# A graph-attention stage: table of h in four parts, index codes and sources moved into the convolution before, a ring of eight one-hots, and the loop over longer lists in groups of four

### What is the reference?

```python
h = (x_flat @ W_gat).reshape(M, HEADS, NUM_EXPERTS)          # M = 16384 in the reference's setup
a_src = (h * att_src).sum(-1); a_dst = (h * att_dst).sum(-1)
e = leaky_relu(a_src[src] + a_dst[dst], negative_slope=0.2)  # 262144 edges and the loops
ee = exp(e - segment_max(e, dst)[dst])
alpha = ee / (segment_sum(ee, dst)[dst] + 1e-16)
agg = segment_sum(h[src] * alpha[:, :, None], dst) + b_gat
scores = layernorm(agg) ...                                  # then top 2 of 4 experts and a gated MLP
```

### Which lines change?

`h` is made in four parts of 16 columns for two of 32: the first two inside the convolution's groups 9 and 13/14, the third amid the last norms, the fourth at the stage's start. `sources_vector` takes the place that the first half of h had in the convolution; `near_codes` goes between the norms. The one-hot ring has 8 columns for 6, so that DVE writes a pair's one-hots four pairs ahead; only the tails of the ring are zeroed, and the bias moves to a buffer of its own. Scans and windows start six pairs earlier (SCAN 14 for 20, OPEN 18 for 24). The loop over longer lists goes in groups of four windows, 12 rounds with one condition and one nested in it for 24 rounds with two, and GpSimd's wait for the last fixed window's messages moves into it. The stores of the tables come ahead of the next stage's weights.

```diff
-MORE = (NW - FIXED + 1) // 2
+GROUPS = (NW - FIXED + 3) // 4
...
-        hot_words = near_weights(6 * 192)
+        hot_words = near_weights(8 * 192)
...
         def graph_h_tensor(pe, i):
-            for t in range(16 * i, 16 * i + 16):
+            for t in range(8 * i, 8 * i + 8):
...
         def each_block(eng, body):
             used = blocks_in_use(eng)
-            with eng.Fori(0, MORE) as i:
-                for b in range(2):
-                    with eng.If(i < used[b]):
+            with eng.Fori(0, GROUPS) as i:
+                with eng.If(i < used[0]):
+                    for b in range(3):
                         body(i, b)
+                    with eng.If(i < used[1]):
+                        body(i, 3)
             return used
...
-        SCAN, OPEN, STEP = 20, 24, 7
+        WIDE = 20
+        SCAN, OPEN, STEP = 14, 18, 7
...
+        def near_floor(v, link):
+            link(v.memset(hot[:, :, 2 * P + 32:3 * P], 0.0))
             link(v.tensor_scalar(near_bias..., -1.0, -FLOOR, ALU.add, ALU.mult))
...
-            link(v.memset(hot_words, 0.0))
...
         def near_hot(v, q):
-            if q >= 3:
-                v.wait_ge(S("near_t"), 2 * (q - 2))
-            k = 2 * q % 6
+            if q >= 4:
+                v.wait_ge(S("near_t"), 2 * (q - 3))
+            k = 2 * q % 8
...
-                    if n + 3 < PAIRS:
-                        near_hot(v, n + 3)
+                    if n + 4 < PAIRS:
+                        near_hot(v, n + 4)
...
         def graph_pool(g):
             for T in range(NT):
                 if T == HNT:
                     g.wait_ge(*done(2))
                     g.iota(col_iota, ...).then_inc(S("col_iota"), 1)
-                    g.wait_ge(S("s3_tok"), 2)
+                if T % QNT == 0:
+                    g.wait_ge(S("s3_tok"), T // QNT + 1)
                     g.sem_inc(S("s3_pool_go"), 1)
...
                 gather_far(n)
-            g.wait_ge(S("s3_msg"), FIXED)
-            g.sem_inc(S("s3_pool_go"), 1)
...
             weights(3)
+            graph_tables(sp)
             weights(4)
...
-                        graph_h_vector(v, link, 1)
-                        near_table(v, link)
-                        sources_vector(v, link)
-                        near_codes(v, link)
+                        graph_h_vector(v, link, 2)
+                        near_table(v, link, 0)
+                        graph_h_vector(v, link, 3)
+                        near_table(v, link, 1)
+                        near_floor(v, link)
                         graph_vector(v, link)
...
-                    conv_vector(v, link, 2, lambda g: ends_vector(v, link) if g == 4 else places_vector(v, link) if g == 9 else None, lambda t: graph_h_vector(v, link, 0) if t == 7 else None)
+                    def between(g):
+                        if g == 4:
+                            ends_vector(v, link)
+                        if g == 9:
+                            places_vector(v, link)
+                            graph_h_vector(v, link, 0)
+                        if g == 14:
+                            graph_h_vector(v, link, 1)
+                    conv_vector(v, link, 2, between, lambda t: sources_vector(v, link) if t == 7 else None, lambda: near_codes(v, link))
```

More of the change, by code:

```diff
@@ L230, in program @@
         spec_n = spare(NT)
-        limits = spare(FIXED + 2 * MORE)
-        list_w = spare(FIXED + 2 * MORE)
+        limits = spare(FIXED + 4 * GROUPS)
+        list_w = spare(FIXED + 4 * GROUPS)
         list_r = spare(8)
@@ L298, in program @@
         near_tab = near_weights(3 * 2 * 256).bitcast(BF16).rearrange("p (i b n) -> p i b n", i=3, b=B)
-        hot_words = near_weights(6 * 192)
-        hot = hot_words.bitcast(BF16).rearrange("p (k n) -> p k n", k=6)
-        near_bias = near_weights(256).bitcast(BF16)
+        hot_words = near_weights(8 * 192)
+        hot = hot_words.bitcast(BF16).rearrange("p (k n) -> p k n", k=8)
         with region() as r:
             src_i = sb("src_i", [P, EPP + 2 * WIN], I32, r)
+            near_bias = sb("near_bias", [P, 512], BF16, r)
             list_rows = sb("list_rows", [P, P], BF16, r)
@@ L349, in program @@
         HNT = NT // 2
+        QNT = NT // 4
         near = cut(8192, FIXED * NEAR, ROW)
@@ L903, in image_vector, with conv_tensor @@
             v.tensor_copy(image_place(st, 0, 1, n), image_rows(n_pair, 1, n)).then_inc(S("img_up"), 1)
-        def conv_tensor(pe, st, weights, between=None):
+        def conv_tensor(pe, st, weights, between=None, late=None):
             p = conv_pad(st)
@@ L955, in conv_tensor @@
                 ln_var(pe, st + 1, 7)
+                if late is not None:
+                    late()
                 ln_back(pe, st + 1, 6)
@@ L969, in conv_scalar, with conv_vector @@
                 ln_root(a, st + 1, n)
-        def conv_vector(v, link, st, between=None, after=None):
+        def conv_vector(v, link, st, between=None, after=None, late=None):
             count = at(st, "conv_add")
@@ L1494, in by_image @@
         def by_image(ap):
-            return ap.rearrange("p (b h t) -> p h b t", b=B, h=2)
+            return ap.rearrange("p (b h t) -> p h b t", b=B, h=4)
         def by_half(ap):
-            return ap.rearrange("p (h b t) -> p h b t", b=B, h=2)
+            return ap.rearrange("p (h b t) -> p h b t", b=B, h=4)
         def graph_h_tensor(pe, i):
             pe.wait_ge(*weights_in(3))
-            for t in range(16 * i, 16 * i + 16):
+            for t in range(8 * i, 8 * i + 8):
                 pe.wait_ge(S("chan"), at(3, "chan") + t // 4 + 1)
-                m = nc.tensor.matmul(bank[4 + i][:, (t % 16) * 32:(t % 16) * 32 + 32], n_pair[:, t * P:(t + 1) * P], W[3, "w_gat"], start=True, stop=True)
+                m = nc.tensor.matmul(bank[4 + i % 2][:, (t % 8) * 32:(t % 8) * 32 + 32], n_pair[:, t * P:(t + 1) * P], W[3, "w_gat"], start=True, stop=True)
             m.then_inc(S("s3_turned_t"), 1)
@@ L1510, in graph_h_vector @@
             H16 = HEADS * GE
-            part = slice(i * HNT, (i + 1) * HNT)
+            part = slice(i * QNT, (i + 1) * QNT)
             v.wait_ge(*weights_in(3))
             v.wait_ge(S("s3_turned_t"), i + 1)
-            link(v.tensor_copy(h_tok[:, part, 0:H16].rearrange("p (b t) f -> p t b f", b=B), bank[4 + i][:, :].rearrange("p (t b f) -> p t b f", b=B, f=H16)))
-            prod16 = a_dst_e[:, 0:HNT * GE, :].rearrange("p (t g) h -> p t (g h)", g=GE)
+            link(v.tensor_copy(h_tok[:, part, 0:H16].rearrange("p (b t) f -> p t b f", b=B), bank[4 + i % 2][:, 0:256].rearrange("p (t b f) -> p t b f", b=B, f=H16)))
+            prod16 = a_dst_e[:, 0:QNT * GE, :].rearrange("p (t g) h -> p t (g h)", g=GE)
             for att, dst in (("att_src", h_tok[:, part, H16:ROW]), ("att_dst", a_dst[:, part, :])):
-                link(v.tensor_tensor(prod16, h_tok[:, part, 0:H16], W[3, att].unsqueeze(1).broadcast_to([P, HNT, H16]), ALU.mult))
+                link(v.tensor_tensor(prod16, h_tok[:, part, 0:H16], W[3, att].unsqueeze(1).broadcast_to([P, QNT, H16]), ALU.mult))
                 link(v.tensor_reduce(dst, prod16.rearrange("p t (h g) -> p t h g", g=GE), AX, ALU.add))
@@ L1540, in blocks_in_use @@
             eng.wait_ge(S("pairs"), 1)
-            return [eng.value_load(blocks_i[0:1, b:b + 1], min_val=0, max_val=MORE) for b in range(2)]
+            return [eng.value_load(blocks_i[0:1, b:b + 1], min_val=0, max_val=GROUPS) for b in range(2)]
         def beyond(i, b):
-            return nc.s_assert_within(FIXED + 2 * i + b, FIXED, NW - 1)
+            return nc.s_assert_within(FIXED + 4 * i + b, FIXED, NW - 1)
         def each_block(eng, body):
             used = blocks_in_use(eng)
-            with eng.Fori(0, MORE) as i:
-                for b in range(2):
-                    with eng.If(i < used[b]):
+            with eng.Fori(0, GROUPS) as i:
+                with eng.If(i < used[0]):
+                    for b in range(3):
                         body(i, b)
+                    with eng.If(i < used[1]):
+                        body(i, 3)
             return used
@@ L1590, in near_bank @@
         def near_bank(q):
-            return 2 + 2 * (q % 2 if q < SCAN else q % 3)
+            return 2 + 2 * (q % 2 if q < WIDE else q % 3)
         def near_before(q):
@@ L1613, in near_turn @@
                 for i in range(3):
-                    m = nc.tensor.matmul(bank[k % 2][:, i * P:(i + 1) * P], hot[:, k % 6, i * P:(i + 1) * P], ident_b[:, :], start=True, stop=True)
+                    m = nc.tensor.matmul(bank[k % 2][:, i * P:(i + 1) * P], hot[:, k % 8, i * P:(i + 1) * P], ident_b[:, :], start=True, stop=True)
                 m.then_inc(S("near_t"), 1)
@@ L1620, in near_gather @@
                 pe.wait_ge(S("near_out"), near_before(q) + 1)
-            if q >= SCAN and near_bank(q) == 6:
+            if q >= WIDE and near_bank(q) == 6:
                 pe.wait_ge(S("s3_list_of"), 16)
@@ L1638, in near_turned, with near_table @@
```

(69 more changed lines are left out.)

### What did one profiled run look like?

The page is one execution under the profiler, slowest core; times in us unless marked ns, Lnnn a source line. Parts: engine busy times, 40 slices in busy tenths (PEclk is TensorE's granted clock), DMA queues, the critical chain, the costliest instruction groups (busy, mean ns, idle before and its releaser), DMA issues.

```text
span 2373.4 us, 25026 instructions
## 1 busy us (share of the span) xinstructions
PE 1753.1 (74%) x9065; PEld 794.3 (33%) x9114; DVE 1656.3 (70%) x2631; ACT 742.4 (31%) x1261; POOL 604.3 (25%) x633
## 2 busy tenths in 40 slices
PE   2655732138978688999991279798779999888889
PEld 0333421133234343444440112334332222234432
DVE  7999999995655678767764575683465555576566
ACT  2400200006611122333331245321356666500053
POOL 1000000007741778777774730000000000000000
PEclk8755665558989799999996579899789999989989
DMA  9400000000000720111111000100000000000000
GB/s 395 181 1 1 1 0 0 0 24 14 14 17 19 20 75 14 27 24 22 29 22 32 9 5 1 28 0 1 1 4 1 1 1 1 8 1 0 0 5 32
DMA packets 55213, 60.98 MB, mean 26 GB/s; under 512 B 39173, under 2 KB 49077, under 8 KB 52661
## 3 DMA queue, kind: packets, MB, share of 16 engines
q1 hardware_dynamic: 36692, 52.16, 7.5%
q0 software_dynamic: 18400, 7.24, 2.7%
HBM read 19.24 MB, written 40.11 MB: 25 GB/s over the span
## 4 chain that ended last, share of the span: by engine, by line
PE 36%; DVE 29%; POOL 21%; issue 10%; ACT 1%; DMA 1%; POOLq 0%; DVEq 0%; ACTq 0%
DVE keys L2433 15%; POOL rows L2159 13%; PE bank L927 8%; PE bank L552 7%; PE bank L589 7%; POOL keys L2315 5%; POOL wide L2182 3%; PE bank L489 2%; DVE x_pair L1486 2%; PE bank L457 2%; PE bank L574 2%; DVE keys L2431 1%; DVE wide L495 1%; PE bank L585 1%; PE bank L1629 1%
## 5 line engine op out<-in xcount | busy, mean ns | idle before, releaser
L838 DVE TENSOR_TENSOR hid<-hid,bank 128x512 f32<-128x512 f32 (+1 forms) x320 | 272.9, 894 | 213.8 <-PE bank L574 212.2
L2433 DVE TENSOR_TENSOR keys<-keys 128x1024 f32<-128x1024 f32 (+1 forms) x388 | 353.3, 952 | 7.3
L1629 PE MATMUL bank<-weights_even,wide 128*128 128x512 bf16 x1401 | 349.9, 383 | 2.7 <-ACT wide L1638 0.2
L2159 POOL DMA_INDIRECT rows<-scratch_row,src_i x306 | 319.7, 1045 | 93.3 <-issue 93.3
L688 ACT ACTIVATE hid<-bank,weights_odd 128x512 f32<-128x512 f32 x448 | 280.7, 684 | 169.9 <-PE bank L552 168.2
L552 PE MATMUL bank<-wide,weights_odd 64*128 64x512 f32 x896 | 269.4, 682 | 17.3 <-ACT hid L688 17.1
L589 PE MATMUL bank<-hid,weights_odd 128*64 128x512 f32 x896 | 243.1, 623 | 0.5 <-DVE hid L838 0.5
L1683 DVE TENSOR_REDUCE wide<-bank 128x32 f32<-128x1024 f32 x119 | 145.3, 1222 | 118.8 <-PE bank L1629 118.1
L1629 PEld LDWEIGHTS bank<-weights_even,wide 128*128 128x128 bf16 x1428 | 141.1, 99 | 158.5 <-issue 6.9
L1638 ACT CAST wide<-bank 128x384 bf16<-128x384 f32 x238 | 102.0, 480 | 251.1 <-PE bank L1614 251.1
L2315 POOL DMA_INDIRECT keys<-scratch_sorted,weights_odd x128 | 122.1, 954 | 221.2 <-DVEq L2486 179.7
(11 more groups left out here) (448 smaller groups left out, 2426.6 us busy)
## 6 DMA issues: line engine op xcount, KB each, us to landing
scratch_sums<-wide SPq DMA_DIRECT2D x12, 2048.0 KB, 36.0
scratch_sums<-sums SPq DMA_DIRECT2D x17, 384.0 KB, 2.8
rows<-scratch_row,src_i POOLq DMA_INDIRECT x306, 2.4
scratch_start<-wide SPq DMA_DIRECT2D x2, 2048.0 KB, 9.5
a_dst_e<-scratch_start SPq DMA_DIRECT2D x1, 4096.0 KB, 13.8
keys<-scratch_sorted,weights_odd POOLq DMA_INDIRECT x136, 2.3
x_pair<-in_x SPq DMA_DIRECT2D x1, 2048.0 KB, 7.7
edge_i<-in_L_ffn_edge_index SPq DMA_DIRECT2D x1, 2048.0 KB, 12.5
```

The costliest lines, as they stand in the source:

```text
L838: v.tensor_tensor(blocks, blocks, bank[4 + b][:, :].unsqueeze(1).broadcast_to([P, KS, 512]), ALU.mult).then_inc(S("scaled"), 1)
L1629: m = nc.tensor.matmul(out_bank[:, :], near_hot_t[:, k % 4, b * P:(b + 1) * P], near_tab[:, i, b, :], start=False, stop=(b == 1 and i == 2))
L2159: g.indirect_dma_start(out=far_rows[:, n % 3 * FAR + c, :], out_offset=None, in_=row_d[:, :], in_offset=at(src_i[:, col:col + 1])).then_in ...
L2433: m = v.tensor_tensor(o, p, q, op)
```

### How long did it take before?

| what | value |
|---|---|
| time, median of 3 (lowest, highest) | 2378.76 us (2376.77, 2380.78) |
| the profiled execution's own time | 2375.11 us |
| its span | 2373.4 us |
| busy: TensorE, DVE, ACT, GpSimd | 1753.1, 1656.3, 742.4, 604.3 us |
| the 306 far fetches (L2159): busy, mean of one | 319.7 us, 1045 ns |
| store of one window's sums, issue to landing | 2.8 us |
| GpSimd's share of the chain that ended last | 21% |

### Faster or slower?

The edit saved 1.4% of the run time.

| | before | changed |
|---|---|---|
| time, median (lowest, highest) | 2379.77 us (2376.77, 2381.09) | 2344.42 us (2341.47, 2348.85) |
| ratio, 95% interval | | 0.9855 (0.9836, 0.9873) |
| the profiled execution's own time | 2375.11 us | 2348.85 us |
| its span | 2373.4 us | 2347.1 us |

The account below looks back on a forecast made before the run. The prediction took GpSimd to bound the kernel from the first scatter to the last fetch of the sums. Its terms, 22 us at the start and 13 us at the end, gave 35 us off: 2345 us, between 2335 and 2358.

Parts of the forecast that it names:

- 22 us at the start of GpSimd's queue: Start of GpSimd's scatters and far fetches: fetches start 19 us sooner and a 2.69 us wait goes, 22 us.
- The scatters: GpSimd's scatters begin near 740 us, wait again for the convolution's end, and finish about 830 to 835.
- The index work as the next limit: Before the far fetches: index work, not scatters, now holds them; it ends 7 us earlier, near 845 us.
- What the change adds to the convolution: Groups 9 and 13: 2 us of DVE and under 2 us of matmuls added, paid back in the last group.
- The wait for the scattered starts: Among GpSimd's early far fetches: the 2.69 us wait for the starts goes.
- The end: After the last far fetch: twelve one-condition rounds take 7 to 9 us for 19; sums fetched 12 to 13 us sooner.
- the second reason: GpSimd's empty loop begins before the last window is closed, so the last store, with its 2.8 us, ends last.
- Windows six pairs earlier: Starting windows about 20 us earlier keeps the wait for used-up windows out of GpSimd's way.
- The way to a slower kernel that was named: Earlier pairs: TensorE at the lower clock makes far fetches wait for messages; near 2385 us, chance of slower 0.02.

### Why was the prediction right?

The forecast was 2345 us, 35 us off, in two terms: 22 us at the start of GpSimd's queue, 13 us at its end. Measured: 2344.42 us. In the traces the two terms are 18.4 and 14.1 us, 32.5 us together; the rest of the agreement is luck, since the stages behind vary by more than the 2.5 us that are missing.

**What made the kernel faster.** GpSimd's 64 scatters and 306 far fetches follow one another mostly at 1.25 to 1.29 us each and set the end of the graph stage. The change starts this queue at 741 us for 773, and so the last far fetch at 1261.1 for 1279.5 (18.4 us). And it takes one wait, the one for the last window's messages, away from in front of GpSimd's empty loop over further windows, so that the sums are fetched 12.9 us after the last far fetch and not 27.0 (14.1 us). With the scatters held until the third part of h, at 790, and all else as changed, the kernel took 2378.9 us, as long as before. With the wait and the old loop of 24 rounds back, it took 2355.2 us; with the old loop and without that wait, 2336.2 us (four executions from 2333.8 to 2349.0).

**The scatters, right.** It was said that they would begin near 740 and end at 830 to 835, with a second wait in between: 741.3, 834.7, and a wait of 5.1 us at 766.7.

**The index work as the next limit, right in kind, too large by 1.7 us.** It was put 7 us sooner, near 845; it ended at 846.7, 5.3 us sooner, and the first far fetch came 0.9 us behind it, 16.5 us sooner and not 19. The term that was mis-sized is DVE's work ahead of the one-hots, which were to come 7 us sooner and came 4.0 us sooner. The table in two halves takes 8.3 us (788.5 to 793.2 and 795.6 to 799.2) where it took 6.1 in one piece (1.0 us of it is one pair of copies that took 1.80 us, for 0.79 us in the other half), and the convolution's last norm came 1.4 us later (785.5 for 784.1), though 1.0 us of that was there before the first changed instruction. What the change adds to the convolution was indeed paid back there, within 0.4 us. From the one-hots to the index work it then took 46.5 us for 47.8; whether the ring of eight gives these 1.3 us is not shown, since with a ring of six it took 47.2 us in one run and 46.4 us in another. With sources and codes put back behind the table, index work and first far fetch moved together, by 3.3 us, while GpSimd stood idle for 15.8 us: it is the index work that holds it, not the scatters. The Trainium skill, DMA: Bandwidth & Descriptors, "Anatomy of one DMA", says that a wait for a semaphore is made on the issuing sequencer and not by the DMA engines. The trace agrees: the 12.89 us stand on GpSimd, ahead of the fetch.

The table's copies and last cast before, and both copies and the last cast of the changed kernel, in DVE's timeline:

```profile
791.63 1.44 DVE L1645 COPY weights_even<-h_tok 128x512 f32<-128x512 f32 x2
...
797.08 0.69 DVE L1648 CAST weights_even<-weights_even 128x1024 bf16<-128x1024 f32 x1
```

```profile
788.51 1.80 DVE L1653 COPY weights_even<-h_tok 128x256 f32<-128x256 f32 x2
...
795.58 0.79 DVE L1653 COPY weights_even<-h_tok 128x256 f32<-128x256 f32 x2
...
798.78 0.44 DVE L1657 CAST weights_even<-weights_even 128x512 bf16<-128x512 f32 x1
```

**The wait for the scattered starts, right.** It was 2.69 us ahead of the fetch of a_dst and went: the last scatter now starts 26.5 us before that fetch, where it started 16.2 us before it.

**The end, right in size, half wrong in reason.** It was said that half the rounds with one condition would take 7 to 9 us for 19, and that the loop would also begin before the last window is closed, 12 to 13 us together; they gave 14.1. The rounds do take 7.1 us, but once the loop begins early they lie off GpSimd's path, and only the second reason counts there. With 24 rounds kept and the wait left inside the loop, the sums still came 12.5 us behind the last far fetch; with the wait ahead of it, 26.9 us. The sequencer hands fetches on faster than they are carried out. In the changed kernel it reads the numbers of blocks at 1247.1 us, with twelve fetches still to start, and is in the loop from 1249; so even 18 us of rounds end before the last store lands, at 1273.2. Fewer rounds with the wait left ahead of them were not run; by the rounds measured (24 at 0.75 us for 12 at 0.59) the sums would then come some 16 us behind the last far fetch, an estimate, so the halving alone would have brought some 11 of the 14.1 us, where moving the wait alone brought all of them. What the halving does give in the changed kernel is room on DVE, which goes through the same loop: 10.5 us for 19.3. With 12 rounds DVE still waits 10.1 us for the fetched sums, with 24 it does not wait, and the chain that ended last runs through its loop. The Trainium skill, Advanced Engine Details and Errata, "Sequencer Loop", says that instructions are read and queued ahead of the engine; its section "Engine Queue Depths" gives GpSimd 8. The trace shows the running ahead, by twelve fetches where the page says 8.

**Windows six pairs earlier, right, and the ring of eight not needed for it.** It was said that the earlier windows keep GpSimd from waiting for used-up windows. In the changed kernel the messages of window 13 are done at 1211 us and GpSimd starts on window 16 at 1238: 27 us of room. The ring of eight shortens a window's seven pairs from 24.8 to 23.6 us, the pace of TensorE's seven pairs at 3.36 us each. With the ring of six put back alone the last far fetch did not move (412.6 us after the first, for 413.5). With the ring of six and windows from pair 24 the room was gone, GpSimd waited six times, and the sums came 8.4 us later (2350.5 us). So these two parts shorten nothing by themselves: they keep GpSimd's earlier queue from being held, and the earlier windows were enough for that. Windows from pair 24 with the ring of eight were not run; by the figures above they would leave about 7 us of room, an estimate, so the ring alone might have been enough too.

**The way to a slower kernel that was named, not seen.** TensorE at the lower clock over the pairs: from 722 us to the first fetch of the sums the granted clock was 0.92, for 0.91 before. The lower clock did bite later, over the experts' first 18 us, and cost the profiled execution 5 us; the same stretch took 44.3 us in the run with 24 rounds and the wait left in the loop.

### What carries over to other kernels?

Where one engine's queue sets the end of a stage, move its first instruction forward by making only what it needs first, and then look for what holds its second kind of work: of 32 us of earlier scatters, 13 were spent waiting for index work of another engine. A wait ahead of control instructions makes the sequencer pay for them in the open; put behind them, the same rounds run while queued work is carried out, so move the wait before counting branches, and then look at the other engines that run the same rounds: 24 of them used up all the 10 us that DVE had. When a change makes an engine earlier, ask which room it uses up: taking the ring of eight back alone cost nothing, taking it back together with the earlier windows cost 8 us.

### What did the hardware show that was not expected?

An empty round of the loop took GpSimd 0.75 us with two conditions and 0.59 us with one and one nested behind it: half the rounds, with one condition evaluated in each, cost 0.4 of the time (7.1 us for 18), more than the quarter that the count of conditions suggests. The Trainium skill, Advanced Engine Details and Errata, "Control Flow Timing", gives about 108 ns for a compare-and-branch and 51 ns for a branch; a round here is several of them and the register work between; no run here times a single branch.

Four of GpSimd's fetches take 3.97 to 5.20 us for 0.94, each beside one of DVE's four scans over the scattered starts. Timeline of DVE and of GpSimd in the changed kernel:

```profile
871.00 4.42 DVE L1886 TENSOR_TENSOR_SCAN a_dst_e<-keys,a_dst_e 128x2048 f32<-128x2048 f32 x1
...
877.78 4.42 DVE L1886 TENSOR_TENSOR_SCAN a_dst_e<-keys,a_dst_e 128x2048 f32<-128x2048 f32 x1
```

```profile
871.46 4.72 POOL L2181 DMA_INDIRECT rows<-scratch_row,src_i  x1 [0.30 <-issue]
876.48 0.94 POOL L2181 DMA_INDIRECT rows<-scratch_row,src_i  x1 [0.30 <-issue]
877.73 0.95 POOL L2181 DMA_INDIRECT rows<-scratch_row,src_i  x1 [0.30 <-issue]
878.98 3.97 POOL L2181 DMA_INDIRECT rows<-scratch_row,src_i  x1 [0.30 <-issue]
```

A fetch that meets a scan ends 0.8 us after it; the four cost GpSimd some 14 us on the path that sets the end. The kernel before has such fetches as well (3.99, 4.58, 4.55 and 5.19 us beside its four scans). That the scan holds the fetch is read from these times; no run moved the scans. The Trainium skill, SBUF — State Buffer, "Who interferes with whom", says that a DVE instruction with two SBUF inputs contends with a GpSimd instruction that reads SBUF, for a pair of ports that is an exclusive lock; the trace agrees, with scans of 4.42 us that the fetches outlast by 0.8 us.
